# Late normalisation work of a half spread over other slots, roots partly on another engine

### What does this kernel compute?

```python
h = tok(x, W, lora_A, lora_B)
n = layernorm(h)
out = lightning_attn(n)                      # per head: scores, states, decay
out = norm_w * out * rsqrt(mean(out * out) + 1e-6)
h = h + (sigmoid(n @ w_gate.T) * out) @ w_out.T
n = layernorm(h)                             # (h - mean) / sqrt(var + 1e-5)
h = h + (silu(n @ gate.T) * (n @ up.T)) @ w_down.T
```

### Which lines change?

The Newton steps of the late roots move from VectorE to GpSimd, in four operations a step instead of three; VectorE keeps the first guess. The late work gets other slots, the residual adds in pairs of tiles. The renewal casts come in another order. The projection that stood twice in the second FFN slot is split: one of the two now stands behind P7 of the third slot.

The loop over the last attention slots becomes straight code.

```diff
@@ the plan of the late work
+LN_LATE = 2 * BT + 3
+NEWTON = 3 * 4
         def late_post(s):
             d = s - HEADS
-            turned = {6: (0, 0), 7: (0, 1), 8: (1, 0), 9: (1, 1)}
-            return (d == 1, {2: 0, 3: 1}.get(d), {4: 0, 6: 1}.get(d), {5: 0, 7: 1}.get(d), turned.get(d))
+            return {"sums": d == 1, "scaled": {2: 0, 4: 1}.get(d),
+                    "added": {3: (0, 0), 4: (0, 2), 5: (1, 0), 6: (1, 2)}.get(d),
+                    "stats": {6: 0, 8: 1}.get(d), "factors": {7: 0, 9: 1}.get(d),
+                    "turned": {8: (0, 0), 9: (0, 1), 10: (1, 0), 11: (1, 1)}.get(d)}
         def f_post(j):
-            turned = {7: (0, 0), 8: (0, 1), 9: (1, 0), 10: (1, 1)}
-            return (j == 2, {3: 0, 4: 1}.get(j), {5: 0, 7: 1}.get(j), {6: 0, 8: 1}.get(j), turned.get(j))
+            return {"sums": j == 1, "scaled": {2: 0, 3: 1}.get(j),
+                    "added": {2: (0, 0), 3: (0, 2), 4: (1, 0), 5: (1, 2)}.get(j),
+                    "stats": {4: (0, 0), 5: (0, 2), 7: (1, 0), 8: (1, 2)}.get(j), "factors": {6: 0, 9: 1}.get(j),
+                    "turned": {7: (0, 0), 8: (0, 1), 10: (1, 0), 11: (1, 1)}.get(j)}
@@ GpSimd
-            def add_scaled(half, beta):
+            def add_scaled(half, added):
+                beta, first = added
...
-                for c in range(BT):
+                for c in (first, first + 1):
+            def newton_steps(y, tmp, x, done):
+                for n in range(done, done + NEWTON, 4):
+                    wait_some(pool, roots, n)
+                    nc.gpsimd.tensor_tensor(tmp, y, y, ALU.mult).then_inc(roots, 1)
+                    pool.wait_ge(roots, n + 1)
+                    nc.gpsimd.tensor_tensor(tmp, tmp, x, ALU.mult).then_inc(roots, 1)
+                    pool.wait_ge(roots, n + 2)
+                    nc.gpsimd.tensor_scalar(tmp, tmp, -0.5, 1.5, ALU.mult, ALU.add).then_inc(roots, 1)
+                    pool.wait_ge(roots, n + 3)
+                    nc.gpsimd.tensor_tensor(y, y, tmp, ALU.mult).then_inc(roots, 1)
+            def rms_factor(half):
+                pool.wait_ge(rms_op, 2 * (half + 1))
+                newton_steps(o_r[:, :], o_newton[:, :], o_var[:, :], rms_roots(half))
+            def late_factors(b):
...
+                newton_steps(rstd[:, :], newton[:, :], var[:, :], done)
+                pool.wait_ge(roots, done + NEWTON)
+                nc.gpsimd.tensor_tensor(newton[:, :], mv[:, :, 0], rstd[:, :], ALU.mult).then_inc(roots, 1)
+                pool.wait_ge(roots, done + NEWTON + 1)
+                nc.gpsimd.tensor_scalar(shift[:, :], newton[:, :], -1.0, None, ALU.mult).then_inc(roots, 1)
-            def low_unit(u):
+            def low_unit(u, behind_c=None):
                 low_c(u)
+                if behind_c is not None:
+                    behind_c()
                 low_a(u)
...
@@ GpSimd, f_slot (third is j == 2 of half 0)
-                low_ow(c.s - 2 if c.first or c.second else c.s - 1)
+                if not third:
+                    low_ow(c.s - 2 if c.first or c.second else c.s - 1)
...
+                    if third:
+                        low_unit(c.unit + 1, lambda: low_ow(c.s - 1))
+                    elif late["factors"] is not None:
+                        low_unit(c.unit + 1, lambda: late_factors(2 + late["factors"]))
...
+                if late["sums"]:
+                    rms_factor(1)
@@ ScalarE, slot: the renewal casts
-                    for x in (B11, T2, T3, B21, T1):
+                    for x in (B11, B21, T1, T4, B22):
                         renew(x, gen, u)
...
-                if gen is not None:
-                    for x in (T4, B22):
-                        renew(x, gen, u)
@@ ScalarE, f_slot
-                if gen is not None:
-                    renew(B11, gen, u)
+                    renew(T2, gen, u)
...
-                    for x in (T3, B21):
+                    for x in (B11, T3):
                         renew(x, gen, u)
...
+                    o_high(c.s, 0, f_mul, 2 * (u - 2 * UNITS) + 1)
+                    if gen is not None:
+                        for x in (B21, T1, T4, B22):
+                            renew(x, gen, u)
+                    if late["scaled"] is not None and third:
+                        scale_block(1, late["scaled"])
+                    o_high(c.s, 1, f_mul, 2 * (u - 2 * UNITS) + 2)
@@ VectorE
-            def rms_factor(half):
-                inverse_root(o_r[:, :], o_newton[:, :], o_var[:, :], rms_op, ROOT_OPS * half)
+                guess(o_r[:, :], o_newton[:, :], o_var[:, :], rms_op, 2 * half)
+            def variance_late(b):
...
+                nc.vector.tensor_scalar(var[:, :], mv[:, :, 1], LN_EPS, None, ALU.add).then_inc(ln_op, 1)
+                dve.wait_ge(ln_op, ops + 2 * BT + 1)
+                guess(rstd[:, :], newton[:, :], var[:, :], ln_op, ops + 2 * BT + 1)
...
+                if gen is not None:
+                    low_x(T2, staged(gen % 2, T2), gen)
                 wait_some(dve, q_dec_done, 2 * c.s)
                 add_x22(u, qq[:, 1, :])
...
                 if gen is not None:
-                    low_x(T2, staged(gen % 2, T2), gen)
-                    low_x(T3, staged(gen % 2, T3), gen)
+                    low_x(T3, staged(gen % 2, T3), gen, (0,))
...
+                if third:
+                    dve.wait_ge(r_back[0], 2 * DMA)
+                    add_outputs(c.s - 2, 0)
+                    o_low(c.s - 1, 0)
+                    o_low(c.s - 1, 1)
@@ TensorE, f_slot
-                unit(c.unit, gen)
+                unit(c.unit, gen, (lambda: project_out(c.s - 2)) if third else None)
...
                 elif c.second:
                     project_out(c.s - 2, True)
-                    project_out(c.s - 1)
```

More of the change, by code:

```diff
@@ L184, in build @@
         f_silu, f_mul = sem("f_silu"), sem("f_mul")
-        ss_summed, o_var_ready, rms_op = sem("ss_summed"), sem("o_var_ready"), sem("rms_op")
+        ss_summed, o_var_ready, rms_op, roots = sem("ss_summed"), sem("o_var_ready"), sem("rms_op"), sem("roots")
         h_back = [sem(f"h_back{x}") for x in range(BLOCKS)]
@@ L362, in _ @@
                 slot(PAIRS - 1, k, 0)
-            for k in range(10):
+            for k in range(HEADS - 2):
                 slot(PAIRS, k, 1)
@@ L368, in _ @@
                     post(0)
[L369 to L373, removed]
+                if k in (4, 6):
+                    store_residual(0, k // 2 - 2)
             for k in range(2):
@@ L378, in f_slot, with load_next @@
                 c = Chunk(j, half)
+                def load_next():
+                    if not isinstance(j, int):
+                        load_unit(c.unit + 2, ffn_w[bass.ds(j + 2, 1)].rearrange("a k p n -> p (a k) n"))
+                    elif half == 0 or j < CHUNKS - 2:
+                        load_unit(c.unit + 2, weights_of(c.unit + 2, None))
                 if c.first:
                     load_ow(c.s - 1, wo[bass.ds(HEADS - 1, 1)])
-                else:
-                    if c.second:
-                        load_ow(c.s - 1, wd[bass.ds(j - 1, 1)])
+                elif c.second:
+                    load_next()
+                    load_ow(c.s - 1, wd[bass.ds(j - 1, 1)])
+                    load_ow(c.s, wd[bass.ds(j, 1)])
+                else:
                     load_ow(c.s, wd[bass.ds(j, 1)])
[L385 to L388, removed]
+                if not c.second:
+                    load_next()
             for j in range(CHUNKS):
@@ L529, in low_unit, with slot @@
                 low_d(u)
-            def slot(i, k, half, scaled=None, renew=None, fresh=False):
+            def slot(i, k, half, late=NOTHING, renew=None):
                 c, p, pp = Slot(i, k, half), Slot(i, k - 1, half), Slot(i, k - 2, half)
@@ L535, in slot @@
                     low_ow(pp.s)
-                low_unit(n)
+                low_unit(n, None if late["factors"] is None else lambda: late_factors(late["factors"]))
                 if renew is not None:
@@ L553, in slot @@
                     low_x(B22, quadrant(xraw, 1, 1), renew)
-                if fresh:
+                if late["sums"]:
+                    rms_factor(0)
+                if late["added"] is not None:
+                    add_scaled(0, late["added"])
+                if c.even:
+                    low_unit(n + 1)
+                    unit_sums(n + 2)
+                if isinstance(c.s, int) and c.s == HEADS:
                     for x in (T4, T1, T2, T3):
@@ L570, in _, with f_slot @@
             slot(PAIRS - 1, 1, 0, renew=1)
[L571 to L575, removed]
+            for k in range(HEADS - 2):
+                slot(PAIRS, k, 1, late_post(HEADS + k))
             slot(2 * PAIRS - 1, 0, 1)
             slot(2 * PAIRS - 1, 1, 1, renew=2)
-            def f_slot(j, half, scaled=None, renew=None):
+            def f_slot(j, half, late=NOTHING, renew=None):
                 c = Chunk(j, half)
                 static = half == 1 and isinstance(j, int)
```

(150 more changed lines are left out.)

78 lines of the change are left out of this document (39 added, 39 removed).

### Where does the old version spend its time?

The page is one execution under the profiler, slowest core; times in us unless marked ns, Lnnn a source line. Parts: engine busy times, 40 slices in busy tenths (PEclk is TensorE's granted clock), DMA queues, the critical chain, the costliest instruction groups (busy, mean ns, idle before and its releaser), DMA issues.

```text
span 1686.6 us, 25431 instructions
## 1 busy us (share of the span) xinstructions
PE 1600.5 (95%) x8032; PEld 1345.7 (80%) x8032; DVE 1104.6 (65%) x1763; ACT 730.8 (43%) x1240; POOL 962.8 (57%) x908
## 2 busy tenths in 40 slices
PE   4999989999999998989898999999988998999998
PEld 3778778888888887878787888887776787888886
DVE  5624115666666667576776567677887788777786
ACT  5443325444444446435445444553343434343332
POOL 4100127666666678668555656677484468656661
PEclk9999999999999999999999999999999999999999
DMA  6545532121221121312212211213131121411111
GB/s 206 174 137 156 150 103 63 60 57 58 69 68 59 62 66 50 103 60 77 90 47 59 58 63 66 68 47 125 57 94 51 38 57 38 156 56 44 51 55 62
DMA packets 97383, 133.32 MB, mean 79 GB/s; under 512 B 6128, under 2 KB 45040, under 8 KB 97312
## 3 DMA queue, kind: packets, MB, share of 16 engines
q1 hardware_dynamic: 96032, 128.10, 24.7%
q0 software_dynamic: 1280, 4.33, 0.8%
HBM read 100.93 MB, written 31.47 MB: 79 GB/s over the span
## 4 chain that ended last, share of the span: by engine, by line
PE 83%; DVE 8%; issue 3%; POOL 3%; ACT 1%; DMA 1%; POOLq 0%; SPq 0%; ACTq 0%; DVEq 0%
PE bank_b L1323 7%; PE bank_b L1325 7%; PE bank_b L1324 7%; PE bank_a L1323 5%; PE bank_a L1325 4%; PE bank_a L1324 4%; PE bank_c L1323 4%; PE bank_c L1324 4%; PE bank_c L1325 4%; PE bank_st L1468 3%; PE bank_kv L1323 2%; PE bank_st L1324 2%; PE bank_st L1325 2%; PE bank_st L1323 2%; PE bank_kv L1324 2%
## 5 line engine op out<-in xcount | busy, mean ns | idle before, releaser
L441 POOL TENSOR_TENSOR w_lo<-wsum,w_hi 128x512 fp32r<-128x512 f32 x160 | 214.0, 1337 | 122.1 <-ACT w_hi L660 66.4
L447 POOL TENSOR_TENSOR wsum<-wraw 128x256 f32<-128x256 f32 x80 | 61.6, 769 | 331.7 <-DMA wraw<-attn_w 278.5
L1323 PE MATMUL bank_b<-xs_hi,w_hi 128*128 128x512 f32 x480 | 190.0, 396 | 27.8 <-DVE qq L1123 15.5
L441 POOL TENSOR_TENSOR w_lo<-wraw,w_hi 128x512 fp32r<-128x512 f32 (+1 forms) x160 | 162.7, 1026 | 80.5 <-ACT w_hi L670 42.9
L1325 PE MATMUL bank_b<-xs_hi,w_lo 128*128 128x512 f32 x480 | 189.6, 395 | 0.0
L1324 PE MATMUL bank_b<-xs_lo,w_hi 128*128 128x512 f32 x480 | 188.9, 394 | 0.0
L764 ACT CAST o_hi<-o 128x512 fp32r<-128x512 f32 x128 | 79.1, 618 | 160.8 <-DVE o L1253 115.0
L441 POOL TENSOR_TENSOR ow_lo<-ow_raw,ow_hi 128x512 fp32r<-128x512 f32 x64 | 88.8, 1388 | 99.7 <-ACT ow_hi L681 99.7
L1323 PE MATMUL bank_a<-xs_hi,w_hi 128*128 128x512 f32 x320 | 129.8, 406 | 5.9 <-ACT u L686 5.9
L1323 PEld LDWEIGHTS bank_b<-xs_hi,w_hi 128*128 128x128 f32 x480 | 91.1, 190 | 50.4 <-issue 27.9
L1325 PE MATMUL bank_a<-xs_hi,w_lo 128*128 128x512 f32 x320 | 125.5, 392 | 0.0
(11 more groups left out here) (268 smaller groups left out, 4353.1 us busy)
## 6 DMA issues: line engine op xcount, KB each, us to landing
wraw<-attn_w SPq DMA_DIRECT2D x48, 512.0 KB, 3.7
v_store<-v_out SPq DMA_DIRECT2D x64, 256.0 KB, 2.2
v_toks<-v_store SPq DMA_DIRECT2D x32, 512.0 KB, 3.6
wraw<-ffn_w SPq DMA_DIRECT2D x32, 512.0 KB, 3.7
v_raw<-v_w SPq DMA_DIRECT2D x32, 256.0 KB, 3.9
ow_raw<-wo SPq DMA_DIRECT2D x32, 256.0 KB, 2.7
ow_raw<-wd SPq DMA_DIRECT2D x32, 256.0 KB, 2.6
tab<-t_store SPq DMA_DIRECT2D x32, 128.5 KB, 3.1
```

Source lines behind the costliest of these rows:

```text
L441: return nc.gpsimd.tensor_tensor(to, x, y, ALU.subtract)
L447: nc.gpsimd.tensor_tensor(wsum[:, 2, :], wraw[:, 1, 0:256], wraw[:, 1, 256:512], ALU.add).then_inc(w_sum, 1)
L1323: nc.tensor.matmul(to, w[0], x[0], start=start, stop=False, skip_group_check=True)
```

### What were the times without the change?

| what | value |
|---|---|
| time, median of 3 (lowest to highest) | 1688.17 us (1686.78 to 1691.7) |
| the profiled execution, its own time | 1688.36 us |
| its span | 1686.6 us |
| busy: PE, PEld | 1600.5 us (95%), 1345.7 us (80%) |
| busy: DVE, ACT, POOL | 1104.6 us (65%), 730.8 us (43%), 962.8 us (57%) |
| the chain that ended last | PE 83%, DVE 8%, issue 3%, POOL 3%, ACT 1%, DMA 1% |

### What did the forecast say?

The prediction took TensorE to bound the kernel, with some 61 us to be had at most. Its terms, 11 + 5 + 2.5 + 5 = 23.5 us off 1688.2, gave 1665 us, range 1648 to 1682 us.

### Did it help?

The kernel now needs 2.5% less time.

The changed kernel takes 1647.49 us (median of four, 1646.93 to 1648.44) against 1688.97 us before (median of four as well, 1686.78 to 1691.7). The ratio is 0.9754, its 95% interval 0.9737 to 0.9771, so 41.5 us are gone.

A forecast was written before the change was run, and what follows sets the result against it.

The forecast's parts named there:

- TensorE bounds the kernel, and the gaps stand where the late work is: Half 1's attention slots and half 0's FFN: TensorE gaps of 20.3 and 25.4 us, none between these places.
- The roots, 11 us: Six late roots: Newton steps leaving VectorE free up to 28 us there, 11 us of it on TensorE's path.
- The clock, 5 us: Granted clock of 0.97 in the late-work stretches: some 5 us come back where gaps go.
- Spreading and renewal order, 5 us: Stage changes: halving a slot's residual adds and statistics, and casting renewed operands in order of use, saves 5 us.
- The split, 2.5 us: Double projection: two projections with their weights no longer end in one slot, saving 2.5 us.
- What stays, the sums of squares, the stores and the transposes through one bank: Sums of squares, stores and transposes through one bank were expected to remain after the change; no size given.
- The way to the other side: GpSimd's tiny operations at 1 us or more delay weights in six slots, 30 us lost, 1695 us; slower: chance 0.06.

### Why the gain was nearly twice what was forecast

The main cause of the 41.5 us is that the Newton steps of the six late roots left VectorE. They stood there ahead of two sums, x22 and u2, that VectorE makes of TensorE's products, and TensorE waited for these sums before it could reuse a bank. With that alone done to the kernel before, it took 1659.62 us, 29.9 us less; with that alone undone in the changed kernel, it took 1679.62 us, 32.1 us more.

The forecast summed four terms to 23.5 us: 11 us for the roots, 5 us for spread work and renewal order, 2.5 us for the split projection, 5 us for the granted clock.

- **TensorE bounds the kernel, and the gaps stand where the late work is.** Right. Of 45.7 us of gaps between 650 and 1450 us 32.3 us were closed. Outside this stretch they stayed, 40.4 us before and 40.3 us after, none of them from 250 to 650 us before.
- **The roots, 11 us.** This is the step that failed: "I put 11 us of it on TensorE's path, as its queue hides a part." The queue hides about a quarter of a root, not more than half. The six roots held VectorE for 32.5 us from guess to end, and TensorE stood still behind them for 4.89, 4.57, 4.37, 3.25, 3.95 and 2.60 us, 23.6 us together; with the clock that came back the roots were worth about 30 us, where the forecast had 11 us and at most the 5 us of the clock. The sum x22 stands right behind a LayerNorm root, and it must clear a bank of TensorE's: only one product, 1.4 us, stands between the one that x22 reads and the next that writes there. Against that stood, in the first of these slots, a root of 6.3 us. With the roots gone none of the six waits was left. The forecast had the size of a root (4.7 us for the steps of one) and missed that the waits of TensorE, by the sum waited for, told what of it was exposed.
- **The clock, 5 us.** Somewhat too small: 7 us by the mean granted clock, 9.0 us by TensorE's busy time. The forecast put it down as a term of all parts, while a good part of it goes with the roots: the clock was 0.985 before and with the roots back on VectorE, 0.989 after and with only the roots moved. By busy time, moving the roots alone gave 4.1 us and undoing them alone took 10.9 us, so how much is theirs is known to some 7 us only. A root was worth up to 7.4 us in its slot, at a wait of 4.8 us.
- **Spreading and renewal order, 5 us.** With the old slots the kernel took 1650.96 us, 3.5 us more, with the old renewal order 1651.95 us, 4.5 us more. By the ratios they are 2.7 and 3.9 us, each with an uncertainty of about 4 us, so neither is told from nothing. The sum, 6.6 to 8.0 us, is a little more than forecast.
- **The split, 2.5 us.** Undone, the kernel took 1652.27 us, 4.8 us more by the medians and 3.4 us by the ratios, again with an uncertainty of about 4 us.
- **What stays, the sums of squares, the stores and the transposes through one bank.** The waits do not bear this out: of the 13.2 us that TensorE still waits between 650 and 1450 us, 11.2 us stand at the three changes of stage.
- **The way to the other side**, tiny operations on GpSimd of 1 us or more that make the next unit's weights late, did not come. They took 0.20 us each and came 0.28 us apart; fourteen take 3.9 us, and TensorE did not once wait for w_lo between 650 and 1450 us.

By the ratios the four parts undone one by one cost 30.6, 2.7, 3.9 and 3.4 us, 40.6 us in sum against 41.5 us measured; by the medians they cost 44.9 us. Within the uncertainty they add up, and little is left for the rest of the change, such as the loop made straight code, which was not undone by itself.

Why a root is so long: in the kernel before, 21 of the 66 operations of guess and steps of the late roots took 0.58 to 1.35 us instead of 0.17 us, so that the 66 took 29.7 us where 66 x 0.165 would be 10.9 us. Each of the 21 started while an instruction of GpSimd ran and ended within 0.05 us of its end; none of the 45 short ones started within one. One of the 21, for example, ran from 832.59 to 833.78 us, beside a weight difference of GpSimd from 832.50 to 833.76 us. The Trainium skill, page "SBUF — State Buffer", section "Who interferes with whom", says that a VectorE instruction with two SBUF inputs contends with a GpSimd instruction that reads SBUF, that one in a two-port mode, which tensor_scalar can enter, contends with GpSimd too, and that the one that issues first has the shared port pair for its whole length while the other blocks. The trace agrees: 15 of the 21 have two inputs in SBUF, the other six are the tensor_scalar operations of the guess. Moving the steps to GpSimd puts both users of that pair into one queue. Spread over three places on VectorE the same operations took 29.4 us and the kernel 1666.54 us: 13 us better than in one piece, 19 us worse than on GpSimd. The lengthening there is 29.4 - 10.9 = 18.5 us of VectorE's time. That it is what costs those 19 us of the kernel's time was not shown, as no kernel had the roots on VectorE without GpSimd beside them; the near agreement of the two numbers is no proof.

### What carries over to other kernels?

Before sizing what a moved operation gives back, list the waits of the bounding engine by the result it waits for and find those that stand behind the operation: here six waits behind six roots, 23.6 us, are the exposed part, and the granted clock behind each wait comes on top. A chain of tiny dependent operations on VectorE is not cheap beside a GpSimd that streams SBUF operands; where GpSimd's instructions followed without a gap, it got through at one operation for each of them, 1.2 us instead of 0.2 us. Put such a chain on GpSimd itself, where the weight differences have slack, if the engine that bounds the kernel waits for VectorE.

### What did the runs show of the hardware?

- An operation of a dependent chain on 4 or 8 columns starts every 0.20 us on VectorE when GpSimd is idle and every 0.28 us on GpSimd; on VectorE beside GpSimd's differences of 512 columns many of them take 1.13 to 1.22 us.
- TensorE's clock falls behind a single wait of under 5 us, though it is busy at once after it. The timeline of TensorE in the kernel before, around the wait for u2 behind the first RMS root:

```profile
734.25 0.39 PE L1325 MATMUL bank_a<-xs_hi,w_lo 128*128 128x512 f32 x1
739.52 0.77 PE L1323 MATMUL bank_b<-xs_hi,w_hi 128*128 128x512 f32 x1 [4.89 <-DVE u L1113]
740.08 0.63 PE L1324 MATMUL bank_b<-xs_lo,w_hi 128*128 128x512 f32 x1
740.51 0.63 PE L1325 MATMUL bank_b<-xs_hi,w_lo 128*128 128x512 f32 x1
```

Matmuls that start 0.23 us apart ahead of the wait start 0.43 us apart behind it, at the lower of the two levels (1.2 instead of 2.4 GHz), until 745.2 us. The stretch from 725 to 750 us has a granted clock of 0.86.
- GpSimd's memset of the accumulators holds up a VectorE operation too: one root operation took 1.35 us, to the end of a memset of 3.52 us that ran beside it. The operation was an integer shift with one tensor input.
